# First attention of a two-layer gated block: two heads on the array's row halves instead of four column quarters

## The chip, the cores and the metric

One Trainium2 chip, all 8 cores. Each core computes 256 of the 2048 query rows on its own; the cores share nothing while they run. The metric is device time in microseconds of the slowest core. A core has TensorE (PE, matmuls into eight banks of PSUM of 512 fp32 columns), VectorE (DVE), ScalarE (ACT), GpSimd (POOL, which reads no PSUM) and SyncE (SP, which issues transfers). They run their own instruction streams in order and wait for each other on semaphores.

## The reference

```python
# first attention: x + tanh(g_xattn[0]) * attention(layernorm(x), ctx); H = 16 heads, D = 16, x is 2048 x 256, ctx 1601 x 256
q = query @ Wq + bq
k, v = jnp.split(kv @ Wkv + bkv, 2, axis=-1)
rel = jnp.abs(jnp.arange(Nk)[None, :] - jnp.arange(Nq)[:, None] - (Nk - Nq))
bias = -slopes[:, None, None] * rel.astype(jnp.float32)
scores = jnp.einsum('bhqd,bhkd->bhqk', q, k) * scale + bias[None]
attn = jax.nn.softmax(scores, axis=-1)
out = jnp.einsum('bhqk,bhkd->bhqd', attn, v)
return out.transpose(0, 2, 1, 3).reshape(B, Nq, E) @ Wo + bo
# then: + tanh(g_ffn[0]) * (block-quantised x) @ (block-quantised weight).T + bias,
# a second attention with 16 heads of 64, and a mixture of 8 experts, top 2
```

## The kernel before

Setup loads the context transposed, splits it and the weights into two half-precision parts, and makes keys, queries and values. Then come the first attention, the first FFN, the second attention and the experts. The change lies in the first attention and in what leads to it.

The 16 heads are taken in four **groups** (iterations n = 0 to 3) of four heads, that is, two pairs (jp = 0, 1) of two heads (j = 0, 1). A pair has 109 rows on the contraction side (`TERMS`): high parts of the keys of both heads in rows 0 to 31 (`HIGH`), low parts (`LOW`), high parts again (`AGAIN`), and 13 rows for the negated maximum and the position slopes. In the queries `QP` the columns of the one head are zero in the rows of the other (`masked0`, with a mask as scale), so that a matmul of 512 columns gives both heads' scores for 256 queries.

The 1601 keys are 13 **tiles** of 128 (`KT`). A **unit** is one tile for one pair, so a group has 26. For a unit PE makes transposed scores in one bank (`score`, `SBANK`, two banks in turn), ACT takes their exponential into `PB` (L650), and PE multiplies the values by it (`weigh`, L1385) into `OBANK`, two units at a time and two to three units later. `tiled(32, ...)` (L1155) cuts every matmul into four of 32 output columns, so that the array stands in one shape, four column quarters, throughout the group.

A softmax maximum is needed before the scores: while group n is worked on, PE makes the scores of group n+1 the other way round, in 32 **chunks** of 400 or 401 keys (`chunk`), four banks in turn (`MBANK`), and DVE reduces each (`chunk_max`, L890). How many chunks go with which unit is written by hand in the plan of `Layer(0, ...)`: 2, 2, 2, 2, 1, 0, 1, 0, 1, 2, 2, 2, 1 and then 2 in each of units 13 to 19, none in the last six. At unit 22 the maxima are transposed (`turn_maxima`) and ACT writes two rows of them into `QP` (`max_row`, L624); the first scores of a group wait for them. Group 0's own maxima are made ahead of the attention, between the value tiles of `values0`.

Keys of tiles 0 and 1 cross the core's own query positions; there a matmul of 128 columns with `XTAB` and `IDP` adds the sign correction.

Work of other stages is put into units by hand: queries of pairs 4 to 7 (`Q0_SLOTS`), the previous group's denominators, reciprocals, spread, division, output step and addition (`den_at` 4, `out_at` 12), on DVE the second attention's weights to half precision (`w1_to_high`, L854), and in group 3 the quantisation of the FFN weight (`quantise`, nine instructions, `FW_SLOT` 9), its transposition (`FWT_SLOT`), and four key chunks of the second attention (`K1_SLOTS`: `keys1`, L584 on ACT, L871 on DVE). `stack` copies the stacked rows of keys by SP's transfers, three for each half or group.

## Time and profile before

| | us |
|---|---|
| median of 3 runs | 413.46 (412.54 to 413.89) |
| the profiled execution | 412.7 |
| its slowest core, first to last instruction | 410.8 (cores 406.3 to 410.8) |
| ahead of the first attention | 0 to 43.4 |
| first attention, groups 0 to 3 | 43.4 to 135.5 |
| first FFN, first maxima of the second attention | 135.5 to 178 |
| second attention | 178 to 366 |
| experts | 366 to 410.8 |

Over the span PE is busy 94%, DVE 73%, ACT 62% and POOL 41%. A matmul counts as busy from its start to its modelled end, so overlapping matmuls make PE look full; the distance from start to start says what it costs. A line of the timeline merges instructions of a kind: start, length, and how many.

### The profile page before, as it was taken

To read this page: it belongs to the slowest core of one execution; us is meant where nothing else is said; L and a number is where in the kernel's file an instruction comes from. 1 tells how busy PE (TensorE), PEld (TensorE's weight loads), DVE (VectorE), ACT (ScalarE), POOL (GpSimd) and SP (SyncE) were. 2 spreads that over 40 slices of the span, in tenths; PEclk is the share of its full clock that TensorE was granted. 3 is DMA by queue.
4 is the path that set the end of the run, shared out by engine and by line. 5 is a ranking of instruction groups with operands and counts; after the bars stand their busy time and mean duration, and the time that the engine had idled before them with its cause. 6 is when DMAs were issued, how large, how long until landed. Compare 5 with 4: busy or idle time off the path is not lost.

```text
span 410.8 us, 14741 instructions; the slowest of 8 cores (406.3 to 410.8 us)
## 1 busy us (share of the span) xinstructions
PE 386.5 (94%) x6436; PEld 296.5 (72%) x6436; DVE 298.8 (73%) x571; ACT 254.0 (62%) x477; POOL 166.5 (41%) x162
## 2 busy tenths in 40 slices
PE   4999898999999999899999999999999998999997
PEld 4577665646454676567898888988889767788886
DVE  5789695898745468978878788797887788547443
ACT  3572877687788346777657677576785673325442
POOL 2250310079940500449764755547566692000000
PEclk9799999999999989999999999999999998999999
DMA  7938132231000103200313102131111600000000
GB/s 191 196 70 180 55 108 102 80 105 57 2 3 3 42 2 86 79 22 0 105 43 104 42 7 100 43 105 42 43 64 42 199 8 2 2 2 2 1 2 27
DMA packets 14705, 24.32 MB, mean 59 GB/s; under 512 B 1275, under 2 KB 9852, under 8 KB 14628
## 3 DMA queue, kind: packets, MB, share of 16 engines
q1 hardware_dynamic: 14225, 23.09, 20.7%
q8 instruction: 51, 0.84, 0.9%
q10 hardware_dynamic: 416, 0.28, 0.2%
q14 instruction: 13, 0.11, 0.1%
HBM read 17.37 MB, written 0.26 MB: 43 GB/s over the span
## 4 chain that ended last, share of the span: by engine, by line
PE 72%; DVE 13%; ACT 5%; POOL 4%; issue 4%; DMA 2%; SPq 0%; POOLq 0%; ACTq 0%; DVEq 0%
PE bank L1155 55%; PE bank L1385 12%; DVE MX L890 7%; POOL ACC L522 4%; ACT PB L650 3%; DMA U<-ctx_t 2%; PE bank L1161 2%; PE bank L1413 1%; DVE U L960 1%; DVE WQ L960 1%; PE bank L1179 1%; PE bank L1540 1%; ACT U L624 1%; ACT R L584 0%; DVE X L936 0%
## 5 line engine op out<-in xcount | busy, mean ns | idle before, releaser
L890 DVE TENSOR_REDUCE MX<-bank 128x1 f32<-128x400 f32 (+1 forms) x256 | 133.2, 567 | 43.0 <-PE bank L1155 42.3
L650 ACT ACTIVATE PB<-bank 128x512 f32<-128x512 f32 (+1 forms) x208 | 120.9, 595 | 45.5 <-PE bank L1155 42.9
L522 POOL TENSOR_TENSOR ACC<-ACC,PB 128x512 f32<-128x512 f32 (+1 forms) x77 | 107.1, 1391 | 59.4 <-DVE ACC L945 32.0
L1155 PE MATMUL bank<-U 109*32 109x128 f16 (+4 forms) x1304 | 73.5, 300 | 4.9 <-ACT PB L650 2.3
L1155 PEld LDWEIGHTS bank<-U 109*32 109x32 f16 x1304 | 34.7, 96 | 32.5 <-ACT PB L650 16.7
L1385 PE MATMUL bank<-PB,U 128*32 128x256 f32 (+2 forms) x520 | 49.5, 380 | 0.9 <-issue 0.6
L1385 PE MATMUL bank<-PB,R 128*64 128x256 f32 (+1 forms) x312 | 42.5, 384 | 0.0
L1155 PE MATMUL bank<-QA,R 128*64 128x256 f16 x312 | 40.6, 276 | 0.8 <-ACT PB L650 0.5
L1155 PE MATMUL bank<-QB,R 128*64 128x256 f16 x312 | 40.7, 276 | 0.0
L1155 PE MATMUL bank<-W1H,CTH 128*64 128x128 f16 (+2 forms) x338 | 37.1, 219 | 0.0
L1155 PE MATMUL bank<-W1L,CTH 128*64 128x128 f16 (+2 forms) x338 | 37.1, 219 | 0.0
L1155 PE MATMUL bank<-W1H,CTL 128*64 128x128 f16 (+2 forms) x338 | 37.1, 219 | 0.0
L871 DVE SCALAR_TENSOR_TENSOR R<-bank,R 64x400 f16<-64x400 f32 (+1 forms) x48 | 27.6, 575 | 9.3 <-ACT R L584 8.2
L1155 PE MATMUL bank<-R,QA 128*64 128x400 f16 (+3 forms) x176 | 30.3, 337 | 2.3 <-DVE QA L882 1.0
L584 ACT ACTIVATE R<-bank 64x400 f16<-64x400 f32 (+1 forms) x48 | 24.0, 500 | 9.6 <-PE bank L1155 9.0
L1385 PEld LDWEIGHTS bank<-PB,R 128*64 128x64 f32 (+1 forms) x312 | 25.0, 139 | 4.6 <-ACT PB L650 0.3
L765 ACT ACTIVATE PB<-bank 128x512 f32<-128x512 f32 (+1 forms) x32 | 16.9, 603 | 17.7 <-PE bank L1155 17.7
L1155 PEld LDWEIGHTS bank<-W1H,CTH 128*64 128x64 f16 (+2 forms) x338 | 26.3, 107 | 1.1 <-issue 0.6
L1385 PEld LDWEIGHTS bank<-PB,U 128*32 128x32 f32 (+2 forms) x520 | 22.4, 115 | 6.6 <-ACT PB L650 1.1
L1155 PEld LDWEIGHTS bank<-W1L,CTH 128*64 128x64 f16 (+2 forms) x338 | 26.3, 107 | 0.9
L1155 PEld LDWEIGHTS bank<-W1H,CTL 128*64 128x64 f16 (+2 forms) x338 | 26.3, 107 | 0.0
L601 ACT ACTIVATE R<-bank 128x512 f32<-128x512 f32 (+1 forms) x24 | 12.1, 514 | 20.9 <-PE bank L1155 20.9
(191 smaller groups left out, 772.7 us busy)
## 6 DMA issues: line engine op xcount, KB each, us to landing
S<-w SPq DMA_DIRECT2D x14, 512.0 KB, 5.3
R<-R SPq DMA_DIRECT2D x12, 200.1 KB, 3.1
U<-W1H SPq DMA_DIRECT2D x6, 200.1 KB, 4.5
U<-ctx_t SPq DMA_DIRECT2D x3, 400.0 KB, 8.5
R<-wk SPq DMA_DIRECT2D x2, 512.0 KB, 4.8
R<-wv SPq DMA_DIRECT2D x2, 512.0 KB, 4.3
WQ<-wq SPq DMA_DIRECT2D x2, 512.0 KB, 3.7
WO<-wo SPq DMA_DIRECT2D x2, 512.0 KB, 4.4
```

The source lines that it names most:

```text
L522: nc.gpsimd.tensor_tensor(out=ACC[0:kr, n % 2, :], in0=ACC[0:kr, n % 2, :], in1=PB[0:kr, s % PR, :], op=ALU.add).then_inc(p_added, 1)
L584: nc.scalar.activation(KAB[s][rows, 0, j, c0:c0 + w], bank[rows, 0:w], ACT.Copy, scale=1 / WSCALE).then_inc(kv_hi, 1)
L601: nc.scalar.activation(V1[p % RING][0:kr, t0:t1, :], bank[0:kr, 0:(t1 - t0) * P].rearrange("p (t c) -> p t c", c=P), ACT.Copy, scale=1 / W ...
L624: nc.scalar.activation(row, turned, ACT.Copy).then_inc(m_row[l], 1)
L650: nc.scalar.activation(PB[0:kr, s % PR, :], SBANK[s % 2][0:kr, :], ACT.Exp, scale=L.scale).then_inc(exp_done[l], 1)
L765: nc.scalar.activation(to[:, half], BANK[i % 4][:, :], ACT.Gelu, scale=1 / WSCALE).then_inc(done, 1)
L871: nc.vector.scalar_tensor_tensor(out=KAB[s][rows, 1, j, c0:c0 + w], in0=bank[rows, 0:w], scalar=1 / WSCALE, in1=KAB[s][rows, 0, j, c0:c0 + ...
L890: nc.vector.tensor_reduce(MX[:, i, qt, ch:ch + 1], MBANK[l][c % len(MBANK[l])][:, 0:w], axis=AX.X, op=ALU.max).then_inc(mx_reduced[l], 1)
L960: nc.vector.scalar_tensor_tensor(out=EW[e][1][:, half], in0=estage[e][:, half], scalar=WSCALE, in1=EW[e][0][:, half], op0=ALU.mult, op1=AL ...
L1155: last = mm(o[at:to], lhs[:, at:to], rhs, **flags)
L1161: mm(bank[:, 0:P], IDF[:, :], IDF[:, :], start=True, stop=True)
L1385: last = mm(OBANK[rows, 0:TC], v, PB[0:kr, s % PR, TC * j:TC * j + TC], start=t == 0, stop=t == KT - 1)
```

## The change

The four heads of a group keep their two pairs, but each head of a pair has 64 rows of its own: high part in 16 rows, low part in 16, the maximum in row 32, the high part again, six rows of position (`TERMS` 55 of 64). Head j of a pair lies in rows 64j and on, of keys and of queries, so that no masks are needed and `QP` has 256 columns for each pair instead of 512. A score matmul has 55 rows, 128 output columns and 256 queries; the two heads of a pair go to the two row halves of the array and to the two banks of a pair of banks. All four heads of a tile fill one pair of banks (`scores0`), and ACT takes the two banks one after the other (`exponents0`). `weigh0` takes a whole tile, two tiles later (`LAG0`), in column quarters as before.

Maxima are made for two heads at once on the row halves (`maxima0`, 16 for each group), and one DVE instruction reduces both banks (`pair_max`, 2 x 401 columns). Scores and maxima share three pairs of banks in a fixed rotation (`PLACE0`), and each use waits for the release of the use before it in that pair; in group 3 there are two pairs, and the third serves the second attention's keys. Group n+1's maxima begin three tiles before group n does (`AHEAD0`) and end at its tile 9; they are turned at tile 11. The slots of other work are now counted in tiles; the denominators stand at tile 3, the division on DVE at tile 5, the output step at tile 6, the quantisation at tile 4 of group 3, and the weights to half precision at tiles 3, 6, 9 and 12 of group 1. The first scores of a group wait for both rows of maxima. `stack` issues six transfers of 16 partitions where it issued three of 32.

```diff
-HIGH, LOW, AGAIN, MAXROW = 0, 32, 64, 96
-POS = 13
-TERMS = MAXROW + POS
+HIGH, LOW, MAXROW, AGAIN = 0, 16, 32, 33
+POSROW = AGAIN + D0
+POS = 6
+TERMS = POSROW + POS
+SPAN = C - (NCH - 1) * (C // NCH)
 ORDER = [8 * (p % 2) + 2 * (p // 2) + j for p in range(PAIRS) for j in range(2)]
...
-    L0 = Layer(0, 4, D0 ** -0.5 / KSCALE, [2, 2, 2, 2, 1, 0, 1, 0, 1, 2, 2, 2, 1, 2, 2, 2, 2, 2, 2, 2], 22, 4, 12)
+    L0 = Layer(0, 4, D0 ** -0.5 / KSCALE, [], 11, 3, 6)
...
-        BANK = [es.enter_context(nc.psum_tensor(f"bank{i}", [P, 512], F32)) for i in range(8)]
+        BANKS = [es.enter_context(nc.psum_tensor(f"banks{i}", [P, 2, 512], F32)) for i in range(4)]
+        BANK = [BANKS[b // 2][:, b % 2, :] for b in (0, 1, 2, 4, 5, 6, 3, 7)]
...
+        AHEAD0 = 3
+        MAXIMA = [[] for _ in range(L0.iters * KT)]
+        for n in range(1, L0.iters):
+            ks = iter(range(AHEAD0 if n == 1 else 0, L0.pairs))
+            for g in range(KT * n - KT - (0 if n == 1 else AHEAD0), KT * n - AHEAD0):
+                t = g % KT
+                for _ in range(2 if t < 10 and t % 3 == 0 and t else 1):
+                    MAXIMA[g].append((n, next(ks)))
+            assert next(ks, None) is None
+
...
+        PLACE0, BEFORE0, last_in = {}, {}, {}
+        def place(use, pair):
+            PLACE0[use], BEFORE0[use] = pair, last_in.get(pair)
+            last_in[pair] = use
+        for k in range(L0.pairs):
+            place(("m", 0, k), k % 2)
+        for k in range(AHEAD0):
+            place(("m", 1, k), k % 2)
+        turns = itertools.count()
+        for g in range(L0.iters * KT):
+            ring = (2, 1, 0) if g < (L0.iters - 1) * KT else (2, 1)
+            place(("s", *divmod(g, KT)), ring[next(turns) % len(ring)])
+            for use in MAXIMA[g]:
+                place(("m", *use), ring[next(turns) % len(ring)])
 
...
-        Q0_SLOTS = {(0, 2): 4, (0, 10): 5, (1, 14): 6, (1, 17): 7}
-
-        FW_SLOT, FWT_SLOT = 9, 24
+        Q0_SLOTS = {(0, 2): 4, (0, 5): 5, (1, 8): 6, (1, 9): 7}
+        W1_SLOTS = {3: (0, 0), 6: (0, 1), 9: (1, 0), 12: (1, 1)}
+
+        FW_SLOT, FWT_SLOT = 4, 12
         SPREAD = 6
...
-        K1_SLOTS = {13: 0, 16: 1, 19: 2, 22: 3}
+        K1_SLOTS = {6: 0, 8: 1, 9: 2, 11: 3}
...
                 for src, to in ((K0H, HIGH), (K0L, LOW), (K0H, AGAIN)):
-                    load(KP[to:to + 32, 2 * n:2 * n + 2, cols], src[32 * n:32 * n + 32, :, cols], done)
+                    for j in range(2):
+                        at, own = 64 * j + to, 32 * n + D0 * j
+                        load(KP[at:at + D0, 2 * n:2 * n + 2, cols], src[own:own + D0, :, cols], done)
...
+            def exponents0(n, t):
+
+                g = KT * n + t
+                if g >= PR // 2:
+                    act.wait_ge(pv_done[0], g - PR // 2 + 1)
+                bank = BANKS[PLACE0["s", n, t]]
+                for j in range(2):
+                    s = 2 * g + j
+                    act.wait_ge(scored[0], s + 1)
+                    nc.scalar.activation(PB[0:keys(t), s % PR, :], bank[0:keys(t), j, :], ACT.Exp, scale=L0.scale).then_inc(exp_done[0], 1)
...
+            def pair_max(n, k):
+
+                h, qt, ch = maxima_of(n, k)
+                if n and k == 0:
+                    dve.wait_ge(m_neg[0], n)
+                dve.wait_ge(mx_scored[0], L0.pairs * n + k + 1)
+                nc.vector.tensor_reduce(MX0[:, h, qt, :, ch], BANKS[PLACE0["m", n, k]][:, :, 0:SPAN], axis=AX.X,
+                                        op=ALU.max).then_inc(mx_reduced[0], 1)
...
+            def attention0():
+                for n in range(L0.iters):
+                    for t in range(KT):
+                        if t == KT - AHEAD0 and n + 1 < L0.iters:
+                            negate_max(0, n + 1)
+                        for m, k in MAXIMA[KT * n + t]:
+                            pair_max(m, k)
+                        if n and t == L0.den_at:
+                            reciprocals(0, n - 1)
+                        if n and t == L0.spread_at + 1:
+                            divide(0, n - 1)
+                        if n == 0 and t == L0.den_at:
+                            add_bias0()
+                        if n == 1 and t in W1_SLOTS:
+                            w1_to_high(*W1_SLOTS[t])
+                        if n == L0.iters - 1:
+                            if t == FW_SLOT:
+                                dve.wait_ge(fw_loaded, 16)
+                                quantise(FW[:, :, :], Z[:, 0], Z[:, 1], KC, fw_q)
+                            if t in K1_SLOTS:
+                                keys1_low(0, K1_SLOTS[t])
+                            if t == FWT_SLOT:
+                                dve.wait_ge(fwt_done, 1)
+                                nc.vector.tensor_copy(FWT[:, :, :].rearrange("p k o -> p (k o)"), BANK[0][:, :]).then_inc(fwt_evac, 1)
+                        if n and t == L0.out_at + 1:
+                            add_heads(0, n - 1)
...
+            def maxima0(n, k):
+
+                h, qt, ch = maxima_of(n, k)
+                p, c0 = 2 * n + h, ch * (C // NCH)
+                use = BEFORE0["m", n, k]
...
+                    if k % (NT * NCH) == 0:
+                        pe.wait_ge(q0_rest, 4 * (p - 1))
+                banks = BANKS[PLACE0["m", n, k]]
+                at = slice(P * qt, P * qt + P)
+                parts = [(0, SPAN)]
+                if ch == 0:
+                    own = slice(P * qt, P * qt + P)
+                    for j in range(2):
+                        mm(banks[:, j, own], XTAB[:, qt, j, :], IDP[:, p, :], start=True, stop=False)
+                    parts = [(P * qt, P * qt + P)] + [(0, P * qt)] * qt + [(P * qt + P, SPAN)]
+                for a0, a1 in parts:
+                    for j in range(2):
+                        rows = slice(64 * j, 64 * j + TERMS)
+                        last = mm(banks[:, j, a0:a1], QP[rows, p, at], KP[rows, p, c0 + a0:c0 + a1],
+                                  start=ch > 0 or a0 != P * qt, stop=True)
...
+            def scores0(n, t):
+
+                kr = keys(t)
+                kt, cols = slice(t * P, t * P + P), -(-kr // 32) * 32
...
+                if t == 0:
+                    pe.wait_ge(m_row[0], 2 * n + 2)
+                banks = BANKS[PLACE0["s", n, t]]
+                blocks = [t, *(b for b in range(NT) if b != t)] if t < CROSS // P else [None]
+                for h in range(2):
+                    if t < CROSS // P:
+                        own = slice(TC * h + P * t, TC * h + P * t + P)
+                        for j, terms in enumerate(((0, 2), (1,))):
+                            for x in terms:
+                                mm(banks[:, j, own], IDP[:, 2 * n + h, :], XTAB[:, t, x, :], start=x < 2, stop=False)
+                    for block in blocks:
+                        a0, a1 = (0, TC) if block is None else (P * block, P * block + P)
+                        for j in range(2):
+                            rows = slice(64 * j, 64 * j + TERMS)
+                            last = mm(banks[0:cols, j, TC * h + a0:TC * h + a1], KP[rows, 2 * n + h, kt][:, 0:cols], QP[rows, 2 * n + h, a0:a1],
+                                      start=block != t, stop=True)
+                            if h and block == blocks[-1]:
+                                last.then_inc(scored[0], 1)
+
...
+            def weigh0(n, t):
+                kr = keys(t)
+                s = 2 * (KT * n + t)
+                pe.wait_ge(exp_done[0], s + 2)
...
+                    h, j = divmod(i, 2)
+                    rows = slice(L0.slot * i, L0.slot * i + L0.slot)
+                    last = mm(OBANK[rows, 0:TC], V0[0:kr, t, 4 * n + i, :], PB[0:kr, (s + j) % PR, TC * h:TC * h + TC],
+                              start=t == 0, stop=t == KT - 1)
+                last.then_inc(pv_done[0], 1)
+
...
+            def attention0():
+                for n in range(L0.iters):
+                    for t in range(KT):
+                        g = KT * n + t
+                        scores0(n, t)
+                        for m, k in MAXIMA[g]:
+                            maxima0(m, k)
+                        if g >= LAG0:
+                            weigh0(*divmod(g - LAG0, KT))
+                        if n and t == L0.den_at:
+
+                            denominators(0, n - 1)
+                        if n and t == L0.spread_at:
+                            spread(0, n - 1)
+                        if n and t == L0.out_at:
+                            output(0, n - 1)
+                        if t == L0.turn_at and n + 1 < L0.iters:
```

PE in the middle of group 0, before; `bank3` and `bank4` are scores, `bank0` to `bank2` and `bank6` maxima, `bank5` the output of the values, `U` keys and queries:

```order
L1385 MATMUL bank5<-PB,U 32x256 x4
L1155 MATMUL bank3<-U 32x512 x4
L1155 MATMUL bank1<-U 32x400 x4
L1155 MATMUL bank4<-U 32x512 x4
L1155 MATMUL bank2<-U 32x400 x4
L1155 MATMUL bank6<-U 32x400 x4
L1385 MATMUL bank5<-PB,U 32x256 x4
```

Two units make a tile, every matmul in quarters. The same place after the change; `banks0` to `banks2` are pairs of banks, L1400 scores, L1370 maxima, L1418 values:

```order
L1418 MATMUL banks3<-PB,U 32x256 x4
L1400 MATMUL banks0<-U 128x256 x4
L1370 MATMUL banks2<-U 128x401 x2
L1370 MATMUL banks1<-U 128x401 x2
L1418 MATMUL banks3<-PB,U 32x256 x4
```

A tile's scores are one row instead of two, and between two rows of values in quarters everything is 128 columns wide on row halves.

DVE in group 3, before: reciprocal and division (`OO`) of group 2, then the quantisation from L807 to L817, then the addition to `X`:

```order
L911 RECIPROCAL REC<-bank 128x8
L918 TENSOR_TENSOR OO<-bank,OO 128x256
L922 TENSOR_TENSOR OO<-OO,COLS 128x256
L807 TENSOR_REDUCE BS<-R 128x16
L809 TENSOR_SCALAR BS<-BS 128x16
...
L816 TENSOR_TENSOR Z<-Z 128x512
L817 TENSOR_TENSOR R<-Z,BS 128x512
L936 SCALAR_TENSOR_TENSOR X<-bank,GATE,X 128x512
```

and after:

```order
L963 RECIPROCAL REC<-banks 128x8
L851 TENSOR_REDUCE BS<-R 128x16
L853 TENSOR_SCALAR BS<-BS 128x16
...
L860 TENSOR_TENSOR Z<-Z 128x512
L861 TENSOR_TENSOR R<-Z,BS 128x512
L970 TENSOR_TENSOR OO<-banks,OO 128x256
L974 TENSOR_TENSOR OO<-OO,COLS 128x256
L916 SCALAR_TENSOR_TENSOR R<-banks,R 64x401 x2
L988 SCALAR_TENSOR_TENSOR X<-banks,GATE,X 128x512
```

The nine instructions of the quantisation have moved from behind the division to between the reciprocal and the division.

## Rows read from the trace of the kernel before

**Rows 1.** Windows: length; busy PE, PEld, DVE, ACT, POOL; clock; DMA share, GB/s

```profile
43.40:65.30 21.90, 21.15 (x534) 12.75 (x534) 16.98 (x34) 17.16 (x32) 4.68 (x5) 1.00 0.34 101
65.30:89.90 24.60, 23.34 (x609) 14.09 (x613) 20.80 (x40) 18.20 (x34) 4.96 (x6) 1.00 0.31 88
89.90:112.80 22.90, 21.72 (x586) 12.06 (x578) 18.70 (x39) 16.73 (x30) 21.48 (x36) 1.00 0.13 37
112.80:135.50 22.70, 21.31 (x450) 10.74 (x438) 11.67 (x22) 19.17 (x37) 6.16 (x6) 1.00 0.04 9
```

**Rows 2.** Timeline of PE in group 3: start, length, instructions

```profile
120.92 0.39 PE L1155 MATMUL bank<-U 109*32 109x512 f16 x4
121.14 1.04 PE L1155 MATMUL bank<-S,OO 128*32 128x256 f32 x16
122.00 0.39 PE L1155 MATMUL bank<-U 109*32 109x512 f16 x4
122.22 0.34 PE L1155 MATMUL bank<-CTH,W1H 128*32 128x401 f16 x4
...
123.25 0.60 PE L1385 MATMUL bank<-PB,U 128*32 128x256 f32 x8
123.68 0.61 PE L1155 MATMUL bank<-U 109*32 109x512 f16 x8
```

**Rows 3.** Timeline of DVE ahead of and in the first attention

```profile
25.30 4.90 DVE L890 TENSOR_REDUCE MX<-bank 128x1 f32<-128x401 f32 x10
...
54.11 8.37 DVE L890 TENSOR_REDUCE MX<-bank 128x1 f32<-128x400 f32 x17 [0.37 <-PE bank L1155]
...
66.18 2.23 DVE L890 TENSOR_REDUCE MX<-bank 128x1 f32<-128x401 f32 x4 [3.48 <-PE bank L1155]
...
86.89 4.18 DVE L854 TENSOR_SCALAR W1H<-R 128x1024 f16<-128x1024 f32 x4
...
118.26 0.42 DVE L918 TENSOR_TENSOR OO<-bank,OO 128x256 f32<-128x256 f32 x1 [1.49 <-PE bank L1413]
...
119.06 0.68 DVE L807 TENSOR_REDUCE BS<-R 128x16 f32<-128x512 f32 x1
...
123.38 0.69 DVE L817 TENSOR_TENSOR R<-Z,BS 128x512 f32<-128x512 f32 x1
```

**Rows 4.** Timeline of ACT: rows of maxima, and exponentials

```profile
42.74 1.20 ACT L624 ACTIVATE U<-bank 1x512 f16<-1x512 f32 x2
...
65.90 1.08 ACT L650 ACTIVATE PB<-bank 65x512 f32<-65x512 f32 x2
...
122.45 0.60 ACT L650 ACTIVATE PB<-bank 128x512 f32<-128x512 f32 x1 [0.48 <-PE bank L1155]
```

**Rows 5.** Groups by line, 43.4 to 135.5: busy us, mean ns, idle before

```profile
L650 ACT ACTIVATE PB<-bank 128x512 f32<-128x512 f32 (+1 forms) x104 | 59.8, 596 | 19.4 <-PE bank L1155 18.1
...
L890 DVE TENSOR_REDUCE MX<-bank 128x1 f32<-128x401 f32 (+1 forms) x96 | 48.2, 565 | 10.9 <-PE bank L1155 10.8
```

**Rows 6.** Timeline of PE where the array changes its shape

```profile
17.26 0.33 PE L1155 MATMUL bank<-CTL,S 128*128 128x400 f16 x1
...
18.96 0.33 PE L1155 MATMUL bank<-CTH,S 128*128 128x400 f16 x1
19.22 1.93 PE L1155 MATMUL bank<-YT,R 128*32 128x256 f32 x24
21.08 0.34 PE L1155 MATMUL bank<-CTH,S 128*128 128x400 f16 x1
```

**Rows 7.** SP's issues of the first stack; issues to landing, 18 to 24 us

```profile
18.22 0.74 SPq L344 DMA_DIRECT2D U<-W1H  x1
...
19.64 6.41 SPq L344 DMA_DIRECT2D U<-W1H  x2
...
U<-W1H SPq DMA_DIRECT2D x2, 100.1 KB, 3.2
```

**Rows 8.** Timeline of PE, the first scores

```profile
43.47 0.24 PE L1155 MATMUL bank<-U 109*32 109x128 f16 x4 [0.77 <-ACT U L624]
```

608 lines of the change are left out of this document (290 added, 318 removed).

## Prediction

> **What bounds the kernel now.** I read the windows first, cut at the first attention's four groups of heads [rows 1]. They take 21.9, 24.6, 22.9 and 22.7 us, 92.1 in all, at a granted TensorE clock of 1.00. No engine fills them: DVE is busy 17.0, 20.8, 18.7 and 11.7 us, ACT 17.2 to 19.2, and PE's 21 to 23 count each matmul to its modelled end. So I next read pitches, start to start, from the timeline. On PE [rows 2]: four column quarters of 512 columns run in 0.22 us, 400 columns in 0.17 (six sets from 122.22 to 123.25, thus 128 columns in 0.055), a tile's values (8 instructions) in 0.43, an output step (16 instructions) in 0.86; a spread has half its columns, 0.43. On DVE 17 maxima of 400 columns take 8.37 us, 0.49 each [rows 3]; on ACT a pair of exponentials takes 1.08, 0.49 apart [rows 4]. From a matmul's end (122.00 + 0.39) to the exponential at 122.45 it is 0.06 us; I take the same the other way.
>
> Added up per group of heads, PE needs 13 tiles x (2 x 0.22 + 0.43) = 11.3, 32 x 0.17 = 5.4 for maxima, 1.2 for tiles that cross the position, 0.2 for turning maxima, then 1.6 (denominators about 0.3, spread, output) behind group 0, and two queries of 0.87 in groups 0 and 1: 19.8, 21.4 and 19.7 us; group 3 has 11.3 + 0.7 + 1.6 + 4.1 (four keys of 1.03) + 0.3 = 18.0. Sum 78.9, so 13.2 of the 92.1 us are **waits between engines**. Two show as rows. The plan gives two maxima to each of units 13 to 19, so DVE needs 4 x 0.49 = 1.96 us for such a tile of keys (the dense run from 54.11). And the maxima are turned at the last moment: DVE sits idle 3.48 us before 66.18 [rows 3]. In all, 96 maxima keep DVE busy 48.2 us, and 104 exponentials wait 18.1 us for PE [rows 5].
>
> **The change, part by part.** *Scores.* A tile of keys was two units of four quarters, 0.44 us. It is now four matmuls of 256 columns on two row halves. No row shows halves side by side; the nearest shows quarters fully side by side. Bounds: 0.22 us if the halves overlap, 0.43 if not. I take 0.22, since quarters of 400 columns take four for the 0.17 us that one full-width matmul takes (ten from 17.26 to 18.96) [rows 2, 6]. *Maxima.* Two heads of 401 columns: 0.17 instead of 0.34, same bounds.
>
> *Changes of array shape.* Before, all of this ran in column quarters. Now each tile goes to row halves for scores and maxima and back to quarters for the values. Such rows exist: the last keys matmul starts at 18.96, takes 0.17 of pitch, and quarters begin at 19.22: 0.09 lost; 24 instructions in 8 rounds of 0.22 end near 20.95 and full width begins at 21.08: 0.13 [rows 6]. I take 0.11, bounds 0.06 and 0.17. Two per tile are 104, three more at each crossing score tile 24, two at each crossing maximum 24: about 152, 17 us of PE. So halving the scores saves 0.22 a tile and two changes of shape take 0.22 back.
>
> The Trainium skill, TensorEngine Tiling (Array Packing), section Tiling Modes, says that changing the mode, not just the tile, drains the engine. By this the trace agrees: about 0.1 us is lost at each [rows 6]. A drain that runs on to the last result would be rival 2 below.
>
> PE per group is then: 13 x (0.22 + 0.43 + 0.22) = 11.3, maxima 16 x 0.17 = 2.7 (2.2 in group 2, whose last three tiles have none), crossing tiles 2.7 (2.4 in group 2, 1.4 in group 3), the rest as before: 18.6, 20.2, 17.7 and 18.7, sum 75.2. PE alone gains 3.7 us.
>
> *DVE.* One instruction reduces 2 x 401 values. From 400 to 512 values a reduction grows from 0.565 us [rows 5] to 0.68 [rows 3], 1.03 ns each; 802 make 0.98, less the 0.075 by which pitch is below duration: 0.90, bounded by 2 x 0.49 above and by 0.83 (half the gain more) below. Group 1's load: 16 x 0.90 + 4.2 (weights to half precision, from 86.89) + 2.0 (reciprocal, division, addition, negation) = 20.6; in groups 0 and 2 about 15 and 14.
>
> *The ring.* Scores and maxima share three pairs of banks. With one of each per tile, a maximum takes the pair of the scores before it, so it waits for both their exponentials; the next scores stand behind it in PE's queue, with the values between. From the end of one tile's exponentials to the start of those two tiles on: 0.06 + maxima 0.17 + change 0.11 + values 0.43 + change 0.11 + scores 0.22 + 0.17 to leave the array + 0.06 = 1.33, then 0.59 + 0.49: 2.41 for two tiles, **1.21 a tile**. In group 3 scores alternate over two pairs and ACT's 0.98 decides. Two such chains interleave, so PE's extra work is not always paid in full. The floor is PE's sum; the ceiling is 13 x 1.21 = 15.7 plus 0.5 for the three tiles with two maxima, crossing tiles 2.7, turning 0.2, queries 1.7 and 0.8 for ACT's two rows of maxima (2 x 0.49, less slack) = 21.6. Group 0: 18.6 to 21.6, **20.2**, about the middle (was 21.9). Group 2, by the same two sums: 17.7 to 20.5, **19.1** (22.9). Group 1: DVE's 20.6, idle about 2.1 us in its first three tiles and 0.7 at the end: **23.4** (24.6).
>
> *Group 3.* The second order piece matters: DVE's quantisation of the FFN weight (119.06 to 124.07, 5.0 us) now stands ahead of the division for group 2, behind it before. PE: two crossing tiles 3.1, two of 1.0, denominators 0.2: 5.3; reciprocal and quantisation to 10.5, division 0.8 to 11.3. PE comes to the output step at 8.4 and **waits 3 us**. Then output 0.9, keys 1.0, six tiles of 0.98, three keys of 1.03 with 0.3 of waits, 1.3 from the last exponential to the last values: **24.0** (22.7). Without that order it would be 21.
>
> *Ahead of it.* Stacking keys takes six transfers for three, 0.71 us each to issue: the first stack's last starts at 21.8 instead of 19.64 and lands 3.2 later [rows 7], at 25.0, while DVE takes the first maximum at 25.30 [rows 3]: with 0.5 us of matmuls this is hidden but for 0.2. There PE alternates maxima and values: 0.17 + 0.66 + 0.22 = 1.05 per pair against 1.0, and DVE's last pairs at 0.90 stand bare: +0.4 with that 0.2. Scores 0 now wait for both rows of maxima (1.20 for two, from 42.74, where 43.47 followed the first): +0.5 [rows 4, 8]. Queries need one ACT instruction each instead of two; ACT has slack there. Costed at nothing: SP's issues for stacks 1 to 3, nine more of 0.71 us, which are over before group 0's tile 10 asks for the third.
>
> *Sum.* 20.2 + 23.4 + 19.1 + 24.0 = 86.7 for 92.1: -5.4, +0.9 ahead: -4.5. The profiled execution took 412.7 us (span 410.8 and 1.9 around it), so 408.2; the median of the runs is 0.8 above it: **409.0 us**.
>
> **Rivals.** *1, coupling and changes cost less* (0.06 a change; groups near PE's and DVE's sums: 17.5, 22, 17, 23 = 79.5, with the 0.9 ahead 11.7 less than now): about 402. For it: the six tiles ahead of a boundary no longer wait for maxima. Against: each wait adds 0.06 twice. *2, slower by the changes of shape*: place, every tile of the first attention, between scores and values; at 0.17 instead of 0.11 they add 152 x 0.06 = 9 us to PE's 75, in groups with no slack: 418. It decides from about 0.15 a change, where the 4.5 us are gone. Against it: 0.09 and 0.13 [rows 6], though between other shapes. *3, the halves do not overlap* (the change doesn't do what it says): scores +0.22 x 52, 45 maxima +0.17, less the waits that this fills, +13; +2.7 ahead: 425. Against it by a page alone: the Trainium skill, TensorE: Matmul & The Clock Gate, Part 3, states that matmuls on different row tiles run together, 3.07 times the rate for four; no run here shows it. *4, the ring pays every extra in full* (21.6, 25.2, 20.5, 24.2 = 91.5, +0.9): 413.8, no change. It needs both chains to carry all extras.
>
> **How the numbers follow.** Forecast (406 to 412) 0.40; rival 1 0.15; rival 4 0.13; rival 2 0.20; rival 3 0.12. Faster by over 0.3%, which is about what a measurement can tell: 0.55; within: 0.13; slower: 0.32. The range leaves out rival 3 and the lower half of rival 1: 404 to 419. The faster side alone is 404 to 412.
>
> **What the next profile would show.** Score matmuls of two halves with near-equal starts and 0.11 between pairs (else rival 3). About 0.11 between the last maxima matmul and the first values matmul (0.17 or more: rival 2). Reductions of 128x802 at 0.90. A step of 1.21 us in the middle of groups 0 and 2. In group 3, PE idle about 3 us, released by the division on DVE; if it is short or absent, that term was wrong. Group 1 bound by DVE, busy over 20 us. Were 1.21 to read 1.4 or more, the forecast fails whatever the rest does.

## Result and profile after

The changed kernel took 416.17 us as the median of its runs, against 413.30 in the same series for the kernel before: a ratio of 1.0068 (95% interval 1.0047 to 1.0089), slower by over 0.3%. The forecast was 409.0 us, faster. The profiled execution took 416.4 us, 414.6 of them on core 4, the slowest. Ratios here and below are over undisturbed executions; where a die ran at a lower clock from end to end, only distances inside the first attention are read.

The windows of core 4, cut as in [rows 1] at the first scores of each group (first: length; then busy PE, PEld, DVE, ACT, POOL; granted clock; DMA share; GB/s):

```profile
45.70:68.56 22.86, 21.47 (x255) 8.39 (x253) 17.96 (x20) 15.07 (x29) 4.29 (x9) 0.85 0.31 94
68.56:92.52 23.96, 21.55 (x317) 9.24 (x317) 18.56 (x26) 16.29 (x32) 6.22 (x11) 1.00 0.30 85
92.52:112.93 20.41, 18.84 (x274) 7.70 (x275) 14.64 (x20) 15.45 (x30) 19.09 (x33) 1.00 0.14 45
112.93:139.45 26.52, 22.22 (x340) 9.82 (x340) 11.63 (x22) 18.46 (x37) 8.79 (x8) 0.94 0.03 7
```

Groups 1 and 2 are shorter than in [rows 1], group 0 is longer by 1.0 us and group 3 by 3.8, and the attention starts 2.3 us later. What comes behind it is the same: 275.2 us here, 275.3 before. The clock column is new: it was 1.00 in all four groups before. The reader should now ask each core:

```profile
core 0: 408.9 us, clock 0.991
...
core 4: 414.6 us, clock 0.971
...
core 6: 408.3 us, clock 0.996
core 7: 413.5 us, clock 0.975
```

All cores run the same program without waiting for each other. They start the first reduction between 24.3 and 26.6 us, so whole spans can't be compared; inside a group of heads the changed kernel takes the same time on every core at a clock of 1.00, and what a core takes above that is the clock's. From each core's timeline of ACT one reads the first exponential of every group. The table has the distances, and that from the last exponential to the end (the lengths differ from the windows' by where they are cut, the last by 1.5 to 1.9 us):

| us | first exponential | group 0 | group 1 | group 2 | group 3 | rest |
|---|---|---|---|---|---|---|
| before, core 5 | 44.10 | 22.29 | 24.34 | 22.82 | 21.24 | 276.04 |
| after, core 4 | 46.84 | 22.86 | 23.96 | 20.41 | 24.67 | 275.88 |
| after, core 0 | 47.25 | 20.88 | 23.95 | 20.41 | 23.00 | 273.40 |

Group 0 is 20.88 on four of the eight cores and 21.8 to 22.9 on four; group 3 is 23.0 on two and 24.3 to 25.4 on six. Before, no core had a lower clock within the first attention. Two short windows of core 4 show where it falls, and one of core 0 how the same stretch looks at full clock (same columns):

```profile
46.60:53.40 6.80, 6.72 (x62) 2.66 (x60) 3.47 (x4) 3.37 (x7) 0.00 (x0) 0.50 0.27 80
125.10:128.50 3.40, 3.40 (x42) 1.49 (x34) 0.00 (x0) 0.00 (x0) 0.00 (x0) 0.50 0.00 0
```

```profile
46.17:53.50 7.33, 6.24 (x90) 2.94 (x88) 5.62 (x7) 4.60 (x9) 0.95 (x4) 1.00 0.26 74
```

0.50 is the lower of the two levels, 1.2 GHz. What PE did before both falls stands in the timeline of core 4:

```profile
43.36 0.40 PE L1223 MATMUL banks<-IDH,MS 128*32 128x128 f16 x8
...
45.42 0.34 PE L1370 MATMUL banks<-U 55*128 55x401 f16 x2 [0.99 <-DVE MX L942]
...
46.84 1.09 ACT L674 ACTIVATE PB<-banks 128x512 f32<-128x512 f32 x2 [1.84 <-PE banks L1400]
...
47.98 0.50 PE L1395 MATMUL banks<-XTAB,IDP 128*128 128x128 f16 x3
...
48.42 0.40 PE L1400 MATMUL banks<-U 55*128 55x128 f16 x4
```

```profile
118.88 0.21 DVE L963 RECIPROCAL REC<-banks 128x8 f32<-128x8 f32 x1 [8.73 <-PE banks L1223]
...
121.23 0.64 PE L1418 MATMUL banks<-PB,U 128*32 128x256 f32 x8
...
124.34 0.42 DVE L974 TENSOR_TENSOR OO<-OO,COLS 128x256 f32<-128x256 f32 x1
124.82 1.73 PE L1223 MATMUL banks<-S,OO 128*32 128x256 f32 x16 [2.95 <-DVE OO L974]
...
128.60 1.03 ACT L615 ACTIVATE R<-banks 64x401 f16<-64x401 f32 x2 [6.03 <-PE banks L1223]
```

Ahead of group 0 the third pair of maxima of group 1 (45.42) waits 0.99 us for DVE's reduction of the first, in whose banks it goes, and the first scores stand behind it in PE's queue. In group 3 PE waits 2.95 us for the division. After each, crossing tiles and the output step run at half speed: three crossing matmuls take 0.44 us of pitch (47.98 to 48.42) where core 0 has 0.27, and the output step 1.49 (124.82 to 126.31) where [rows 2] have 0.86.

The inner steps are as the change meant them to be. PE in the middle of group 0, core 4, at full clock:

```profile
61.49 0.39 PE L1400 MATMUL banks<-U 55*128 55x256 f16 x4
61.72 0.34 PE L1370 MATMUL banks<-U 55*128 55x401 f16 x2
62.00 0.64 PE L1418 MATMUL banks<-PB,U 128*32 128x256 f32 x8
62.57 0.39 PE L1400 MATMUL banks<-U 55*128 55x256 f16 x4
```

Scores 0.23, maxima with the change to quarters 0.28, values with the change back 0.57: a tile of 1.08 us. With 0.17 and 0.43 taken off [rows 2], the changes of shape cost 0.11 and 0.14. The groups by line that answer to [rows 5], 45.7 to 139.5:

```profile
L674 ACT ACTIVATE PB<-banks 128x512 f32<-128x512 f32 (+1 forms) x104 | 55.8, 596 | 17.4 <-PE banks L1400 16.8
L942 DVE TENSOR_REDUCE MX<-banks 128x2 f32<-128x802 f32 x47 | 45.2, 989 | 13.2 <-PE banks L1370 12.7
```

### The profile page after: what moved, and what is told of

It reads as the page before. It is cut to its first block, busy times and chain, and to the rows that moved or that the text cites. A ratio compares the mean times of both kernels' runs of the same rounds, so it can differ in the third digit from the quotient of the medians.

```text
span 414.6 us, 12453 instructions; the slowest of 8 cores (408.3 to 414.6 us)
## 1 busy us (share of the span) xinstructions
PE 384.1 (93%) x5340; PEld 278.6 (67%) x5340; DVE 293.9 (71%) x506; ACT 246.5 (59%) x469; POOL 168.5 (41%) x175
## 3 DMA queue, kind: packets, MB, share of 16 engines
q1 hardware_dynamic: 14486, 23.32, 20.9%
## 4 chain that ended last, share of the span: by engine, by line
PE 68%; DVE 14%; ACT 7%; POOL 5%; issue 4%; DMA 2%; SPq 0%; POOLq 0%; DVEq 0%; ACTq 0%
PE banks L1223 47%; PE banks L1481 9%; ACT PB L674 4%; POOL ACC L559 4%; PE banks L1418 3%; DVE MX L934 3%; DVE MX L942 3%; PE banks L1370 2%; PE banks L1400 2%; DMA U<-ctx_t 2%; PE banks L1229 2%; PE banks L1510 1%; PE banks L1395 1%; DVE U L1012 1%; DVE WQ L1012 1%
## 5 line engine op out<-in xcount | busy, mean ns | idle before, releaser
L934 DVE TENSOR_REDUCE MX<-banks 128x1 f32<-128x400 f32 (+1 forms) x128 | 69.1, 570 | 31.3 <-PE banks L1223 30.8
L690 ACT ACTIVATE PB<-banks 128x512 f32<-128x512 f32 (+1 forms) x104 | 61.1, 595 | 26.1 <-PE banks L1223 25.0
L942 DVE TENSOR_REDUCE MX<-banks 128x2 f32<-128x802 f32 x64 | 61.8, 990 | 15.8 <-PE banks L1370 14.9
L674 ACT ACTIVATE PB<-banks 128x512 f32<-128x512 f32 (+1 forms) x104 | 55.8, 596 | 17.4 <-PE banks L1400 16.8
L1481 PE MATMUL banks<-PB,R 128*64 128x256 f32 (+1 forms) x312 | 42.4, 383 | 0.0
L1223 PE MATMUL banks<-QA,R 128*64 128x256 f16 x312 | 40.8, 277 | 0.8 <-ACT PB L690 0.5
L1223 PE MATMUL banks<-QB,R 128*64 128x256 f16 x312 | 40.7, 276 | 0.0
L1223 PE MATMUL banks<-W1H,CTH 128*64 128x128 f16 (+2 forms) x338 | 37.1, 219 | 0.0
L1223 PE MATMUL banks<-W1L,CTH 128*64 128x128 f16 (+2 forms) x338 | 37.1, 219 | 0.0
L1223 PE MATMUL banks<-W1H,CTL 128*64 128x128 f16 (+2 forms) x338 | 37.1, 219 | 0.0
L1418 PE MATMUL banks<-PB,U 128*32 128x256 f32 (+1 forms) x416 | 33.7, 395 | 1.5 <-ACT OO L663 0.7
L809 ACT ACTIVATE PB<-banks 128x512 f32<-128x512 f32 (+1 forms) x32 | 16.9, 603 | 17.7 <-PE banks L1223 17.7
L632 ACT ACTIVATE R<-banks 128x512 f32<-128x512 f32 (+1 forms) x24 | 12.1, 514 | 20.9 <-PE banks L1223 20.9
```

Of the source, the lines that this page charges most:

```text
L632: nc.scalar.activation(V1[p % RING][0:kr, t0:t1, :], bank[0:kr, 0:(t1 - t0) * P].rearrange("p (t c) -> p t c", c=P), ACT.Copy, scale=1 / W ...
L674: nc.scalar.activation(PB[0:keys(t), s % PR, :], bank[0:keys(t), j, :], ACT.Exp, scale=L0.scale).then_inc(exp_done[0], 1)
L690: nc.scalar.activation(PB[0:kr, s % PR, :], SBANK[s % 2][0:kr, :], ACT.Exp, scale=L1.scale).then_inc(exp_done[1], 1)
L809: nc.scalar.activation(to[:, half], BANK[i % 4][:, :], ACT.Gelu, scale=1 / WSCALE).then_inc(done, 1)
L934: nc.vector.tensor_reduce(MX[:, i, qt, ch:ch + 1], MBANK[c % 2][:, 0:w], axis=AX.X, op=ALU.max).then_inc(mx_reduced[1], 1)
L942: nc.vector.tensor_reduce(MX0[:, h, qt, :, ch], BANKS[PLACE0["m", n, k]][:, :, 0:SPAN], axis=AX.X, op=ALU.max).then_inc(mx_reduced[0], 1)
```

## Experiments

The theory after this reading: two waits that the new order makes let the clock fall, and the clock costs the slowest core 3.6 us; one of the waits (2.95 us) costs its own length beside. Its rivals: the fall has another cause; the quantisation is only moved; the ring's order is at fault. In the diffs, `-` is the changed kernel, and only the lines that matter are shown. Group lengths are from first to first exponential, in group 3 to the end of the last; in the changed kernel they repeat from core to core within 0.03 us where the clock is 1.00.

**1. Quantisation behind the division.**

```diff
-        FW_SLOT, FWT_SLOT = 4, 12
+        FW_SLOT, FWT_SLOT = 5, 12
```

> The changed kernel with one number different: the quantisation of the FFN weight stands at tile 5 of group 3, behind the division on DVE (as before the change), not at tile 4. Theory A (the wait of 2.95 us at PE's output step, and the fall of the clock to half speed that starts in it, both hang on this order): no idle of PE before the output step, the granted clock 1.00 through group 3 on all cores, group 3 from first to last exponential 20 us where the slowest core took 24.67 and undisturbed ones 23.0; in all about 4.5 us less than the changed kernel's 416.2, so 411.7, a ratio to before near 0.996. Theory B (the five microseconds of quantisation are only moved: now the low parts of the second attention's keys stand behind them on DVE, and PE waits for the key banks instead): group 3 22 to 23 us, 414 to 415.

Measured: 411.24 us, ratio to before 0.9941 (0.9919 to 0.9963), that is, faster. Group 3 is 19.86 us on all eight cores, at a clock of 1.00. The timeline (core 5) has no idle time of PE ahead of the output step:

```profile
120.03 0.42 DVE L974 TENSOR_TENSOR OO<-OO,COLS 128x256 f32<-128x256 f32 x1
...
120.38 0.68 DVE L851 TENSOR_REDUCE BS<-R 128x16 f32<-128x512 f32 x1
...
120.66 0.64 PE L1418 MATMUL banks<-PB,U 128*32 128x256 f32 x8
...
121.11 1.05 PE L1223 MATMUL banks<-S,OO 128*32 128x256 f32 x16
```

Theory A holds, theory B falls: no new wait takes the place of the one removed. The order alone cost 3.15 us at full clock (23.01 to 19.86) and 4.8 on core 4. Group 0 still has its fall: four cores at 21.8 to 23.0, four at 20.9.

**2. The waits kept, filled with constant matmuls.** `keep_clock` multiplies a constant 128x128 matrix into a bank that nobody reads then; each of its matmuls is two rows of the trace.

```diff
             for k in range(AHEAD0):
+                if k == 2:
+                    pe.wait_ge(v0_evac, KT)
+                    keep_clock(BANK[3], 4)
                 maxima0(1, k)
...
+                        if l == 0 and n == 2:
+                            keep_clock(BANK[0], 12)
                         pe.wait_ge(on_done[l], n + 1 + i)
```

> The changed kernel with matmuls of a constant put into its two long waits of PE: four of 128 fp32 columns (0.22 us each) between the second and third maxima pair of group 1 ahead of the first scores, and twelve ahead of the output step in group 3, where PE waits 2.95 us. Both waits stay, nothing is moved. Theory A (beyond the waits themselves, the fall of the granted clock that follows them costs 2.0 us in group 0 and 1.3 to 1.6 us in group 3 on the slowest core): clock 1.00 on all cores in both groups, group 0 20.9 us and group 3 23.0 us on every core, and 3 to 3.5 us less than 416.2: 413. Theory B (the clock falls there for another reason, or the steps that run at the lower clock are not the ones that decide): unchanged, 416, or slower by what the constant matmuls take, up to 0.5 us.

Measured: 413.9 us, ratio 0.9996 (0.9979 to 1.0014): no difference from before. Group 0 takes 20.7 to 20.9 us on every core and group 3 23.00 to 23.03, at 1.00. The constant matmuls (L1229) of core 4 end within 0.2 us of what was waited for, and the instructions behind them start where they did: the third maxima pair 1.08 us behind the start of the first reduction (1.05 in the changed kernel), the output step 0.06 us behind the division.

```profile
43.60 1.16 PE L1229 MATMUL banks<-IDF 128*128 128x128 f32 x8
43.61 3.69 DVE L942 TENSOR_REDUCE MX<-banks 128x2 f32<-128x802 f32 x4 [1.11 <-PE banks L1370]
44.69 0.34 PE L1370 MATMUL banks<-U 55*128 55x401 f16 x2
```

```profile
119.01 2.94 PE L1229 MATMUL banks<-IDF 128*128 128x128 f32 x24
...
121.55 0.42 DVE L974 TENSOR_TENSOR OO<-OO,COLS 128x256 f32<-128x256 f32 x1
122.03 1.07 PE L1223 MATMUL banks<-S,OO 128*32 128x256 f32 x16
```

This takes the clock away from the waits, which stay, so it prices it: 0.72% of the ratio, some 3 us, and 1.0 to 2.0 and 1.3 to 2.4 us in the groups of the cores that had the fall. It also shows that without the clock the change would still have won nothing: of the miss some 4.8 us are other steps.

**3. Two maxima pairs ahead of the first scores.**

```diff
-        AHEAD0 = 3
+        AHEAD0, FIRST0 = 3, 2
...
-            for k in range(AHEAD0):
+            for k in range(FIRST0):
                 maxima0(1, k)
...
-                for _ in range(2 if t < 10 and t % 3 == 0 and t else 1):
+                for _ in range(2 if t < 10 and t % 3 == 0 and t or g == 4 else 1):
```

The loop stands on PE and on DVE.

> The changed kernel with two maxima pairs of group 1 ahead of the first scores, not three; the third goes into group 0 (tile 0), which has a second one at tile 4. Theory A (the third pair uses the banks of the first, so it waits for DVE's reduction of 0.99 us, and scores 0 stand behind it on PE): first scores 1.2 us sooner, the first exponential at 45.6 where it was 46.84 on the slowest core, group 0 at full clock more often since PE's idle time of 1.1 us ahead of it is gone; with the clock kept 3 us less than 416.2 (413.2), without 1.2 less (415). Theory B (DVE is the engine that ends group 0, and a reduction later at its start is a reduction later at its end): group 0 longer by 0.9 us, total within 0.5 us of 416.2.

Measured: 414.7 us, 1.0034 (1.0016 to 1.0052). From the first reduction to the first exponential it is 20.08 us, 0.58 less than the 20.66 of the changed kernel, where 1.2 was expected; group 0 is 21.60, 0.72 longer. The row shows why the first is so small: another wait was right behind the one removed, that for both rows of maxima (core 0).

```profile
44.93 0.33 PE L1395 MATMUL banks<-XTAB,IDP 128*128 128x128 f16 x3 [0.71 <-ACT U L656]
```

Two cores of eight have a lower clock just ahead of group 0 (39.7 to 43.1 us on core 4), and their group 0 is 0.3 us longer; on none does it fall inside. Theory B is near on the length of group 0 (0.72 us, 0.9 said); whether DVE is the reason, as it says, this doesn't show. At full clock the attention and what leads to it are 0.14 us longer than in the changed kernel, so what the median gains can only be the clock; the two intervals overlap, so this gain is not shown by the totals.

**4. Values ahead of the maxima.**

```diff
                         scores0(n, t)
-                        for m, k in MAXIMA[g]:
-                            maxima0(m, k)
                         if g >= LAG0:
                             weigh0(*divmod(g - LAG0, KT))
+                        for m, k in MAXIMA[g]:
+                            maxima0(m, k)
```

> The changed kernel with PE's order in a tile scores, values, maxima where it is scores, maxima, values. The number of changes of array shape stays at two a tile (maxima and the next scores are neighbours). Theory A (ring: a maxima pair waits for the exponentials of the tile before, and the values, which wait for nothing, stand behind it, so 1.33 us lie between one tile's exponentials and those two tiles on; now 0.7): groups 0, 1 and 2 shorter by 0.5 to 1.5 us each, 3 us less than 416.2 in all, 413. Theory B (steps are set by PE's own sum and DVE's reductions of 0.94 us; the waits in the ring are short): within 0.5 us of 416.2. Theory C (maxima come later in each tile, DVE starts later and idles more): up to 2 us slower.

Measured: 418.9 us, 1.0123 (1.0101 to 1.0146). At full clock group 0 is 21.00 (+0.12), group 1 24.26 (+0.31), group 2 21.75 (+1.34). The chain of theory A gained nothing; maxima reach DVE later, and what stands behind them is late: the output step of group 2 (core 1) now waits for the division,

```profile
102.19 1.07 PE L1223 MATMUL banks<-S,OO 128*32 128x256 f32 x16 [0.74 <-DVE OO L974]
```

and in group 0 four cores of eight lose 2.6 to 2.9 us to a lower clock. Theory C: the groups are 1.8 us longer at full clock, where up to 2 was said.

**5. Both causes of the lower clock away:** the edit of 1 and the first part of 2.

> The changed kernel with the quantisation behind the division (tile 5 of group 3) and the four constant matmuls ahead of the third maxima pair, that is, with both causes of a lower clock taken away. Theory A: groups of 20.85, 23.95, 20.41 and 19.86 us on every core at a granted clock of 1.00, 85.1 in all where the kernel before takes 90.7; ahead of them 2.6 us more between the first maximum and the first exponential (20.7 to 20.8 us where before has 18.0 to 18.8); so 3 us less than before: 410.3, a ratio of 0.9925. Theory B (the clock falls somewhere later instead, the lost work is only moved): no better than the run with the quantisation alone moved, 411.2.

Measured: 0.9919 (0.9890 to 0.9947), from two of its eight runs, 409.6 and 409.9 us, where 410.3 was expected. Groups on core 0: 20.86, 23.95, 20.41, 19.86, and within 0.3 us of this on all, at 1.00. Inside the groups this is theory A. In the total the gain over experiment 1 (0.9941) lies inside the intervals, and five of the eight cores have a lower clock just ahead of group 0 (see 11 and 12).

**6. Two more changes of shape for each maxima pair** (base: 5).

```diff
+                if n and (n > 1 or k >= AHEAD0):
+                    for i in range(4):
+                        mm(banks[32 * i:32 * i + 32, 0, 0:4], IDH[:, 0:32], IDH[:, 0:4], start=True, stop=True)
```

> As the run before it in this list, with four matmuls of 4 columns in column quarters put ahead of each maxima pair inside the groups (into its own banks, which the maxima then overwrite): two more changes of array shape for each pair, 13 in group 0, 16 in group 1, 13 in group 2, none in group 3. Theory A (a change costs 0.11 to 0.14 us, as the distances from start to start read, and PE decides the step): 2 x 0.12 + 0.05 = 0.3 us each, groups 0 and 2 longer by 3.8 us, group 1, where DVE decides, by less. Theory B (the ring's waits decide, PE has slack behind them): groups 0 and 2 longer by under 2 us. Theory C (rival 2 of the forecast: 0.17 or more a change): over 5 us in groups 0 and 2. Group 3 19.86 us in all cases.

Measured, inside the attention alone and on every core (the ratio, 1.0097, also holds up to 10 us that two cores lost behind it, where nothing was changed): group 0 21.66 (+0.81), group 1 24.31 (+0.36), group 2 21.56 (+1.15), group 3 19.86. Between scores and maxima of the same shape there are now four small quarters (core 0, L1362; L1403, L1373 and L1421 are scores, maxima and values here):

```profile
108.58 0.39 PE L1403 MATMUL banks<-U 55*128 55x256 f16 x4
108.91 0.19 PE L1362 MATMUL banks<-IDH 128*32 128x4 f16 x4
109.03 0.34 PE L1373 MATMUL banks<-U 55*128 55x401 f16 x2
```

Scores to small quarters take 0.33, 0.11 more than 0.22; small quarters with the change back 0.12. A plain tile goes from 1.08 to 1.29. So a change of shape costs about 0.11, and rival 2, which wanted 0.17, is out. But 13 pairs add 0.8 and 1.15 us to groups 0 and 2, and not 13 x 0.21 = 2.7: theory B. In the tiles that are not plain a small extra on PE appears only in part (0.06 to 0.16 us in most of group 2), as other waits stand in them.

**7. Values of two tiles at once, half the changes** (base: 5).

```diff
-                        if g >= LAG0:
+                        if g > LAG0 and g % 2:
+                            weigh0(*divmod(g - LAG0 - 1, KT))
                             weigh0(*divmod(g - LAG0, KT))
```

> As the first of this list, with the values of two tiles made at once behind every odd tile, where each tile's were made behind the tile after the next: one change to quarters and one back for two tiles, so half of them go. Theory A (PE decides the step, a change is 0.11 to 0.14 us): 0.25 us less for every two tiles, 1.6 us less in groups 0 and 2 each and 1 in group 3, 4 us in all, 406. Theory B (the exponentials and maxima then wait for 0.86 us of values at once, and ACT stands still for it): groups 0 and 2 not shorter, or up to 1 us longer; groups 1 and 3 longer by up to 0.9 us, since there the last values of the group before come one tile later and ACT's copy of them waits.

Measured: 420.5 us, 1.0112 (1.0029 to 1.0195). Group 0 21.88 (+1.0), group 2 21.0 to 21.2 (+0.7), group 1 26.4 to 28.9, group 3 21.3 to 23.9; in the last two the clock is lower again for a stretch (in group 1 on seven cores, 26.4 is the eighth). Sixteen values matmuls stand together, and the exponentials wait (group 2, core 1):

```profile
104.51 1.07 PE L1418 MATMUL banks<-PB,U 128*32 128x256 f32 x16
...
106.00 1.09 ACT L674 ACTIVATE PB<-banks 128x512 f32<-128x512 f32 x2 [0.41 <-PE banks L1400]
```

Theory B. Groups 1 and 3 are worse than it said, 2.5 to 5 and 1.5 to 4 us.

**8, 9, 10. What bounds group 1** (base: 5). The forecast said DVE. The timeline of core 0 (of 5) shows PE waiting elsewhere, at tiles 8 to 10:

```profile
80.16 1.07 PE L1223 MATMUL banks<-YT,R 128*32 128x256 f32 x16 [0.42 <-DVE X L988]
...
84.94 0.27 PE L1365 MATMUL banks<-IDP,XTAB 128*128 128x128 f16 x2 [1.28 <-POOL U L502]
...
85.60 1.99 DVE L942 TENSOR_REDUCE MX<-banks 128x2 f32<-128x802 f32 x2 [1.23 <-PE banks L1370]
```

```diff
-        Q0_SLOTS = {(0, 2): 4, (0, 5): 5, (1, 8): 6, (1, 9): 7}
+        Q0_SLOTS = {(0, 2): 4, (0, 5): 5, (1, 0): 6, (1, 1): 7}
...
-        W1_SLOTS = {3: (0, 0), 6: (0, 1), 9: (1, 0), 12: (1, 1)}
+        W1_SLOTS = {(1, 3): (0, 0), (1, 9): (0, 1), (2, 1): (1, 0), (2, 7): (1, 1)}
```

The first piece is 8 (with the waits that the sooner use of the bank needs), the second 9, both 10.

> As the run with both causes of a lower clock taken away (groups 20.85, 23.95, 20.41, 19.86 us), with the queries of pairs 6 and 7 made at tiles 0 and 1 of group 1 in place of tiles 8 and 9. Theory A (group 1 is not bound by DVE, as the forecast had it: its DVE sits idle 5.3 us ahead of maxima, and its long steps are tile 8 at 2.58, tile 9 at 2.11 and tile 10 at 2.70 us, where PE waits 0.42 us for the addition to X, makes the queries, and waits 1.28 us for the four GpSimd instructions that finish them, which the maxima of group 2 need): group 1 shorter by 1.5 to 2 us, 22.2, the rest unchanged, total 1.7 us less. Theory B (group 1 is DVE's: 16 reductions, 2.7 us of weights and 2 us of other work): group 1 within 0.3 us of 23.95.

> As the run with both causes of a lower clock taken away, with two of DVE's four conversions of the second attention's weights (0.68 us each) moved from tiles 6 and 12 of group 1 to tiles 1 and 7 of group 2. Theory B of the run before (group 1 is DVE's): group 1 shorter by 1.4 us, group 2 longer by 0 to 0.7. Theory A (its waits are for the queries): group 1 shorter by at most 0.3 us and group 2 longer by up to 0.7, so no gain.

> Both edits at once, queries of pairs 6 and 7 at tiles 0 and 1 of group 1 and two of the weight conversions in group 2. If DVE becomes the next bound of group 1 once the queries are early, group 1 is shorter than with the queries alone, by 0.5 to 1 us (21.5), and group 2 longer by less: total 2 us less than 410. If DVE still has slack there, the same as with the queries alone.

| | ratio to before | group 1 | group 2 |
|---|---|---|---|
| 5 | 0.9919 (0.9890 to 0.9947) | 23.95 | 20.41 |
| 8, queries early | 0.9892 (0.9862 to 0.9922) | 23.34 | 20.41 |
| 9, weights later | 0.9907 (0.9876 to 0.9937) | 23.73 | 21.45 |
| 10, both | 0.9913 (0.9887 to 0.9938) | 22.83 | 21.20 |

Neither theory of 8 is right in size: queries early bring 0.61 us where 1.7 was said, since PE makes them at tiles 0 and 1 instead (steps of 2.73 and 2.28 us, where 5 has 1.87 and 1.39) and the step at tile 9 is 2.40 where it was 2.11. Theory B of group 1 falls: half of DVE's conversions away bring 0.22. Together they bring 1.12, more than the sum of both, of which group 2 gives back 0.79; with the queries early the same conversions are worth 0.51. Alone (9), group 2 gives back 1.04, more than group 1 gains. Groups 1 and 2 share their work, and no single engine binds group 1. The four kernels' intervals overlap, so their order among each other is open; all four are faster than the kernel before.

**11, 12. A third place.** In the changed kernel cores 1, 5 and 7 have a lower clock ahead of the attention too, behind PE's waits at the last maxima pairs of group 0, whose reductions stand bare. Core 0 has the same two waits and keeps its clock. (Cores 5 and 6 also have a low stretch at the first maxima, 25.2 to 28.6 us on core 6, which no experiment was made for.) Core 7, timeline and window:

```profile
39.50 0.34 PE L1370 MATMUL banks<-U 55*128 55x401 f16 x2 [0.70 <-DVE MX L942]
40.40 0.34 PE L1370 MATMUL banks<-U 55*128 55x401 f16 x2 [0.56 <-DVE MX L942]
```

```profile
40.80:44.40 3.60, 3.60 (x48) 2.29 (x47) 1.54 (x3) 1.37 (x3) 1.39 (x3) 0.55 0.74 140
```

Experiment 11 is 2 with constant matmuls there as well, 12 is 8 with them.

```diff
             for k in range(L0.pairs):
+                if k >= L0.pairs - 2:
+                    pe.wait_ge(q0_full, 3)
+                    keep_clock(BANK[7], (4, 2)[k - L0.pairs + 2])
                 maxima0(0, k)
```

> The run with both waits filled (experiment with constant matmuls in two places), and six more constant matmuls in a third: ahead of the attention, four before the last but one and two before the last maxima pair of group 0, where PE waits for DVE about 1.0 and 0.7 us. In the changed kernel three cores of eight have a lower clock from there to the first scores, and take 22.0 to 23.4 us from the first reduction to the first exponential, where the others take 20.7 to 20.9. Theory A (the same mechanism as at the other two places): 20.7 us on every core, granted clock 1.00 from 24 to 140 us on every core, groups unchanged (20.85, 23.95, 20.41, 23.0); by up to 1.3 us less than the run with two places (413.9), 413. Theory B (these falls are of another kind, as they come while values are made): still two to five cores above 21.9.

> The quantisation behind the division, constant matmuls at the start of group 0 and in the third place of the run before this, and the queries of pairs 6 and 7 early: 20.7 us to the first exponential on every core, groups of 20.85, 23.34, 20.41 and 19.86 us. Theory A: 1.0 to 1.3 us less than the same without the third place (410.1 us, ratio 0.9892), so a ratio of 0.986 to 0.987. Theory B (as above): the same 0.989.

Measured: 11 is 412.9 us, 0.9988 (0.9974 to 1.0003), 12 is 409.1 us, 0.9889 (0.9869 to 0.9909). From the first reduction to the first exponential it is 20.75 to 21.06 us on all 16 cores of the two, and the clock is 1.00 on each from 24 us to the end of the attention: theory A on the mechanism. With the third place left open (2 and 5 to 10), 15 of 56 cores had the fall there. The size is not shown: against 2 (0.9996) and 8 (0.9892) both gains lie inside the intervals, and 12 came out at the 0.989 of theory B where theory A said 0.986 to 0.987. 12 has the lowest ratio of all, 1.1% under the kernel before.

## Why the forecast was wrong

The forecast for the profiled execution was 408.2 us, 8.2 short of 416.4. By windows of core 4, with the clock's share taken against the cores that kept 1.00 (group 3 at full clock: 23.00 + 1.85 = 24.85):

| us | forecast | measured | of it clock | rest of the miss |
|---|---|---|---|---|
| ahead, to first scores (before 43.4) | +0.9 | +2.3 | 0 | 1.4 |
| group 0 | 20.2 | 22.86 | 1.98 | 0.7 |
| group 1 | 23.4 | 23.96 | 0 | 0.55 |
| group 2 | 19.1 | 20.41 | 0 | 1.3 |
| group 3 | 24.0 | 26.52 | 1.67 | 0.85 |

The miss of 8.45 us in this table stands against 8.2 in all; 275.2 for 275.3 behind the attention and 1.8 for 1.9 around the span are the difference.

**The step that failed on the sign is one that was not there: no term and no rival priced the clock.** All durations were read at 1.00, and nothing asked what a wait of PE does to the work behind it. It cost core 4 3.65 us and made "no gain" (0.9996 in experiment 2) into "slower" (1.0068). The forecast gain of 4.5 us was lost before that, by the 4.8 us in the last column: above all groups 0 and 2 were put at a middle that has nothing behind it, and what stands ahead of the first scores was put too low. The time lies inside the forecast's range of 404 to 419, but not by its mechanism. The wait of group 3 was in the forecast, and right: 3 us said, 2.95 read, 3.15 by experiment 1. But a rival "the waits that this order makes let the clock fall" should have stood beside it. The Trainium skill, TensorE: Matmul & The Clock Gate, Part 1, says that the array's slow state is the default and that activity is what lifts it. By this the traces agree: 0.50 behind both waits of core 4, 1.00 on every core where constant matmuls fill them.

**Scores on row halves: right.** Two matmuls of 256 columns on each half take 0.23 us together, for 0.22; rival 3 (0.43) is out. **Changes of shape: right**, 0.11 and 0.14 for 0.11, bounds 0.06 to 0.17; rival 2 had the right sign with the wrong mechanism.

**The ring: wrong.** 1.21 us a tile was said; plain tiles of group 2 take 1.06 to 1.08 with a maxima pair, PE's own sum, and 0.97 without, ACT's. But the groups are not 13 plain tiles. The sequence of steps of group 2 on core 0 is 1.87, 1.39, 1.23, 1.63, 1.83, 1.06, 2.44, 1.39, 1.08, 1.92, 0.97, 2.34, 1.25: two maxima in a tile, crossing maxima, denominators, output and turning each lengthen their own tile, and the plain tiles between them don't get shorter for it. So groups 0 and 2 came out at 20.88 and 20.41, the latter at the ceiling of 20.5 (floor 17.7), where I had taken the middle between PE's sum and the ring. Rival 4 (every extra in full) was nearest in group 2 (20.5); in group 0 it said 21.6 and is as far off as the forecast's 20.2. Where it was near, it was for this reason and not for the ring's. Experiments 4 and 7, both meant to relieve PE or the ring, made it worse.

**Group 1: nearly right in size, wrong in mechanism.** DVE was said to be busy 20.6 us and to bind; it is busy 18.56 of 23.96 us and idle 5.3 us ahead of maxima. PE's waits for the queries and POOL's part of them (1.28 us) are another part: moving the queries brought 0.61, half of the conversions 0.22.

**Group 3:** 24.0 said (its terms add up to 23.8), 24.85 at full clock, 26.52 with the clock. Of the 0.85, 0.65 is there already when DVE's reciprocal starts, 5.95 us into the group where 5.3 was said. Without the quantisation's place 21 was said; experiment 1 has 19.86 + 1.85 = 21.7.

**Ahead of it:** stacks hidden but for 0.2, which the rows don't contradict (the first reduction starts at 25.17 on the mean of cores, 24.98 before, but the cores of a run differ by over 2 us). From that reduction to the first exponential core 0 takes 2.4 us more than before, and core 4 takes 1.9 more than core 5 before. On core 0 these are: reductions one by one with their matmuls 0.8 (16.90 for 16.09), where the forecast had 0.2; from the start of the rows of maxima to the exponential 2.98 for 1.35, of which the second row is 0.6 (0.5 said), the third maxima pair 0.6 by experiment 3, and the rest, 0.4, I put down to an exponential's now needing the crossing scores of four heads, which no run takes apart. The last two were missed. The order printed for PE showed both; I had priced what the queue holds, not what stands in it ahead of the first scores.

## What to carry to other kernels

When a change makes TensorE wait, price the wait twice: its length, and the same work behind it at half clock if the granted clock falls; then ask the cores one by one, since the slowest is the one on which it falls. Where the wait can't go, constant matmuls inside it kept the clock here and cost less than 0.1 us; where it can (a five-microsecond block of VectorE work moved behind the short step that TensorE needs), removing it can give more than the change it came with: 0.9941 for 1.0068. And add up the steps of the tiles that carry extras one by one: here a middle between a floor and a ceiling was wrong by 0.7 and 1.3 us in two groups.
